# Attention, convolution and expert layers on one core: the order of work in the first period and in the last two groups

**Trace summary.** One profiled execution on the slowest core, in us unless ns is written; L12 is line 12 of the kernel. 1 busy time (PEld: TensorE's weight loads), 2 busy tenths in 40 slices (PEclk: granted clock), 3 DMA queues, 4 the chain that ended last, 5 costly groups with the idle time before them and its releaser, 6 DMA issues. The chain is left out here.

```text
span 385.5 us, 6136 instructions
## 1 busy us (share of the span) xinstructions
PE 356.7 (93%) x2160; PEld 313.0 (81%) x2160; DVE 281.3 (73%) x503; ACT 157.7 (41%) x309; POOL 160.6 (42%) x140
## 2 busy tenths in 40 slices
PE   3899789798999999999999999999999998999896
PEld 2599668686898988988898988888897986787695
DVE  2959998886669955988578956986578749784453
ACT  4645754463326322552337322662235224431400
POOL 4496655867348205660348106640237025510000
PEclk9999999989999999999999999999999998999999
DMA  8759104010342113310340123110350003203101
GB/s 278 284 121 301 26 27 138 4 24 2 109 113 57 26 51 103 118 27 0 109 159 11 20 62 101 54 28 0 111 163 18 11 27 111 82 2 85 51 29 54
DMA packets 23219, 29.88 MB, mean 78 GB/s; under 512 B 2464, under 2 KB 12832, under 8 KB 23200
## 3 DMA queue, kind: packets, MB, share of 16 engines
q1 hardware_dynamic: 22448, 28.18, 23.9%
q10 hardware_dynamic: 752, 1.45, 1.1%
HBM read 19.13 MB, written 8.39 MB: 71 GB/s over the span
## 5 line engine op out<-in xcount | busy, mean ns | idle before, releaser
L1013 POOL TENSOR_TENSOR soft<-soft,smx 128x512 f32<-128x512 f32 x32 | 33.7, 1052 | 48.2 <-DVE smx L1238 48.0
L1000 POOL TENSOR_TENSOR vdiag<-tmp,keep 128x1024 fp32r<-128x1024 f32 x8 | 15.8, 1972 | 90.9 <-PE aux L410 90.8
L766 ACT ACTIVATE soft<-soft 128x512 f32<-128x512 f32 x32 | 20.2, 631 | 65.1 <-POOL soft L1013 65.0
L1024 POOL TENSOR_TENSOR soft<-soft,srec 128x512 f32<-128x512 f32 x32 | 36.6, 1145 | 12.0 <-DVE srec L1245 11.5
L408 PE MATMUL feat<-y,wd 128*128 128x256 f32 x128 | 36.7, 287 | 0.0
L409 PE MATMUL feat<-y,wd 128*128 128x256 f32 x128 | 36.2, 283 | 0.0
L410 PE MATMUL feat<-c,wq 128*128 128x256 f32 x128 | 36.2, 282 | 0.0
L409 PE MATMUL feat<-c,wq 128*128 128x256 f32 x128 | 36.2, 282 | 0.0
L410 PE MATMUL feat<-y,wd 128*128 128x256 f32 x128 | 36.1, 282 | 0.0
L408 PE MATMUL feat<-c,wq 128*128 128x256 f32 x128 | 36.1, 282 | 0.0
L720 ACT ACTIVATE probsT<-soft 128x512 fp32r<-128x512 f32 x32 | 20.2, 638 | 28.6 <-DVE soft L1256 28.5
(11 more groups left out here) (235 smaller groups left out, 1121.3 us busy)
## 6 DMA issues: line engine op xcount, KB each, us to landing
xin<-swap SPq DMA_DIRECT2D x16, 256.0 KB, 2.6
x<-in_x SPq DMA_DIRECT2D x14, 256.0 KB, 2.7
swap<-x SPq DMA_DIRECT2D x14, 256.0 KB, 2.4
out<-x SPq DMA_DIRECT2D x14, 256.0 KB, 2.0
staging<-in_x SPq DMA_DIRECT2D x6, 512.0 KB, 4.6
kdiag<-kv_hl SPq DMA_DIRECT2D x60, 32.0 KB, 2.0
wq_raw<-in_wq SPq DMA_DIRECT2D x2, 512.0 KB, 8.6
wo_raw<-in_wo SPq DMA_DIRECT2D x2, 512.0 KB, 11.0
```

The lines of the kernel that those rows point to most:

```text
L766: act.activation(soft[:, p, :], soft[:, p, :], ACT.Exp).then_inc(s_exp, 1)
L1000: pool.tensor_tensor(vdiag[:, 0:2 * GB * 4 * HD].rearrange("p (n c d) -> p n c d", c=4, d=HD), vnat.rearrange("p (n e) -> p n e", e=2 * HD ...
L1013: pool.tensor_tensor(s, s, smx[:, p, :].unsqueeze(2).to_broadcast((P, 2 * HC, SEQ)), ALU.subtract).then_inc(s_sub, 1)
L1024: pool.tensor_tensor(s, s, srec[:, p, :].unsqueeze(2).to_broadcast((P, 2 * HC, SEQ)), ALU.mult).then_inc(s_norm, 1)
```

**Starting point.**

- time, median of 3 runs: 389.41 us (387.94 to 389.85)
- the profiled execution's own time: 387.27 us
- its span: 385.5 us
- TensorE matmul busy: 356.7 us, 93%
- VectorE busy: 281.3 us, 73%
- ScalarE busy: 157.7 us, 41%
- GpSimd busy: 160.6 us, 42%
- TensorE busy in 40 to 110 us: 61.2 of 70 us
- TensorE busy in 110 to 290 us: 178.0 of 180 us
- TensorE busy in 290 to 386 us: 86.6 of 96 us
- granted clock in 70 to 80, 80 to 90 and 320 to 330 us: 0.93, 0.90, 0.83

**Reference program.**

```python
def cond(x, emb, W0, b0, W1, b1, W2, b2, weight, bias_k):   # 8 mixing kernels, weighted per sequence
    h = gelu(gelu(emb @ W0 + b0) @ W1 + b1)
    att = softmax(h @ W2 + b2)                              # (64, 8)
    agg_w = einsum('bk,koi->boi', att, weight[..., 0])      # 32x32 over tokens, per sequence
    return einsum('boi,bih->boh', agg_w, x) + (att @ bias_k)[:, :, None]

def attn(h, Wq, Wkv, Wo):                                   # 32 query heads of 16, one k and v head
    q, k, v = h @ Wq, *split(h @ Wkv)
    s = einsum('bqhd,bkd->bhqk', q, k) * 16**-0.5 + alibi   # causal
    return einsum('bhqk,bkd->bqhd', softmax(s), v).reshape(b, s, 512) @ Wo

def cond2(x, c, weight, c_weight, bias):                    # 9 taps, 4 groups, over 512
    return conv1d(x, weight) + (c @ c_weight.T)[:, :, None] + bias[None, :, None]

def ffn(x, W_org, down, up, keys, Wq):                      # 8 experts of rank 64
    co = softmax((x.mean(1) @ Wq.T) @ keys.T / 128**0.5)
    return x @ W_org.T + einsum('be,bser,ero->bso', co, einsum('bsi,eir->bser', x, down), up)

x = x + attn(cond(x, ...), ...)
x = x + ffn(cond2(x, ...), ...)
```

**Modification.** On TensorE four matmuls that only filled time (`warm(4)`) are gone, the mixing product of group 2 stands ahead of the attention product of group 0, and the transposes of group 2 stand between its two halves; keys and the first scores come ahead of the output product. ScalarE, GpSimd, VectorE and the DMA queue are reordered to match. At the end the scores of group 7 stand within the rank-down product of group 5, the attention products and output products of groups 6 and 7 follow each other, and the convolution of group 7 stands within the rank-down product of group 6. `kdiag` and a new `x1_last` share memory, so that group 7 has its own residual buffer. In the loop only coef_exp, coef_2 and coef_3 are moved a little, and each score tile waits for its own transpose in place of all four.

TensorE in the diff:

```diff
-            pe.wait_ge(s_sub, PAIRS)
-            warm(4)
+            mix(2)
+
+            attend(0, 0)
+            c1_transpose(2)
+            attend(0, 1)
+            kv(2)
+            pe.wait_ge(o_hi, 2)
+            pe.wait_ge(o_lo, 2)
+            scores(1, 0)
+            scores(1, 1)
+            queries(2, 0)
+            split_ready("wo")
+            out_proj(0, 0)
+            out_proj(0, 1)
+            scores(1, 2)
+            scores(1, 3)
+            queries(2, 1)
+            mix(3)
+            queries(2, 2)
+            conv(0, 0)
+            pe.wait_ge(q_lo, 5)
+            conv(0, 1)
+            queries(2, 3)
+            split_ready("worg")
+            base(0, 0)
+            c1_transpose(3)
+            base(0, 1)
...
+            lora_down(a, 0)
+            lora_down(a, 1)
+            pe.wait_ge(s_bias, PAIRS * g)
+            scores(g, 0)
+            scores(g, 1)
+            lora_down(a, 2)
+            lora_down(a, 3)
+            scores(g, 2)
+            scores(g, 3)
+            lora_up(a, 0)
+
+            pe.wait_ge(s_bias, PAIRS * GROUPS)
             attend(b, 0)
             attend(b, 1)
-            lora_up(b - 1, 0)
+            lora_up(a, 1, (0,))
             out_proj(b, 0)
             pe.wait_ge(h_lo, 2 * b)
             out_proj(b, 1)
-            scores(g, 0)
-            scores(g, 1)
-            lora_up(b - 1, 1, (0,))
-            scores(g, 2)
+            attend(g, 0)
+            lora_up(a, 1, (1,))
+            attend(g, 1)
+            out_proj(g, 0)
+            pe.wait_ge(o_hi, 2 * NQ * GROUPS)
+            pe.wait_ge(o_lo, 2 * NQ * GROUPS)
             conv(b, 0)
-            lora_up(b - 1, 1, (1,))
             conv(b, 1)
-            scores(g, 3)
-            pe.wait_ge(out_add, NQ * b - 1)
+            out_proj(g, 1)
+            pe.wait_ge(out_add, NQ * a + 1)
             base(b, 0)
             pe.wait_ge(out_add, NQ * b)
             base(b, 1)
+            coef_scores(b)
             lora_down(b, 0)
             lora_down(b, 1)
-            coef_scores(b)
-            attend(g, 0)
-            pe.wait_ge(co_dve, CO * b + 4)
-            attend(g, 1)
+            conv(g, 0)
             lora_down(b, 2)
-            out_proj(g, 0)
-            out_proj(g, 1)
             lora_down(b, 3)
+            pe.wait_ge(h_lo, 2 * b + 1)
+            conv(g, 1)
             lora_up(b, 0)
-            conv(g, 0)
-            conv(g, 1)
-            lora_up(b, 1)
             base(g, 0)
             base(g, 1)
+            lora_up(b, 1)
             coef_scores(g)
```

The start and end of it elsewhere (VectorE, then the DMA queue):

```diff
+            mix_reduce(2, products)
             s_shifted(0, 0, True)
             s_maximum(0, 0)
...
                 if not first:
-                    dve.wait_ge(s_tr, PAIRS * g)
+                    dve.wait_ge(s_tr, PAIRS * (g - 1) + p + 1)
...
+            o_rest(b, 0)
+            s_total(g, 2)
+            s_transpose(g, 0, False)
+            o_rest(b, 1)
+            s_total(g, 3)
+            s_transpose(g, 1, False)
+            attn_residual(b, 0)
+            out_residual(a, 0)
+            s_transpose(g, 2, False)
+            s_transpose(g, 3, False)
+            attn_residual(b, 1)
+            probs_rest(g, 2)
+            probs_rest(g, 3)
+            o_rest(g, 0)
+            out_residual(a, 1)
+            xph_rest(b, 0)
```

```diff
+            sp.wait_ge(s_mm, PAIRS * GROUPS)
+            for q in range(NQ):
+                load_x1(g + 1, q)
             exchange(g)
-            store(g - 1, 0)
-            store(g - 1, 1)
             for q in range(NQ):
-                reload_x1(g + 1, q, g - 1)
+                store(g - 1, q)
```

More of the change, by code:

```diff
@@ L224, in build @@
         x1_in = [sem(f"x1_in{q}") for q in range(NQ)]
+        x1_last_in = [sem(f"x1_last_in{q}") for q in range(NQ)]
         k_spread = sem("k_spread")
@@ L288, in spread_k @@
             def spread_k(g):
[L290 to L293, removed]
+                if isinstance(g, int):
+                    sp.wait_ge(s_mm, PAIRS * g)
+                    sp.wait_ge(kv_hi, g + 1)
+                    sp.wait_ge(kv_lo, g + 1)
                 else:
@@ L356, in _ @@
             spread_k(1)
[L358 to L365, removed]
+            exchange(0)
+            load_x(4)
+            spread_k(2)
+            with sp.Fori(2, GROUPS - 3) as g:
+                for q in range(NQ):
+                    store(g - 2, q)
+                for q in range(NQ):
+                    reload_x1(g - 1, q, g - 2)
+                exchange(g - 1)
                 load_x(g + 3)
                 spread_k(g + 1)
-            front_and_back(1, first=True)
-            with sp.Fori(2, GROUPS - 3) as g:
-                front_and_back(g)
             g = GROUPS - 3
@@ L388, in _ @@
                 load_x1(g, q)
-            spread_k(g + 1)
+            sp.wait_ge(s_mm, PAIRS * GROUPS)
+            for q in range(NQ):
+                load_x1(g + 1, q)
             exchange(g)
-            store(g - 1, 0)
-            store(g - 1, 1)
             for q in range(NQ):
-                reload_x1(g + 1, q, g - 1)
+                store(g - 1, q)
             exchange(g + 1)
@@ L608, in _ @@
                 queries(1, c)
-            pe.wait_ge(s_sub, PAIRS)
-            warm(4)
-            def front_and_back(g, first=False, more=True):
+            mix(2)
[24 more added lines that the diff above has]
+            base(0, 1)
+            coef_scores(0)
+            split_ready("wd")
+            lora_down(0, 0)
+            lora_down(0, 1)
+            pe.wait_ge(q_lo, 6)
+            lora_down(0, 2)
+            lora_down(0, 3)
+            split_ready("wu")
+            lora_up(0, 0)
+            lora_up(0, 1)
+            with pe.Fori(2, GROUPS - 2) as g:
                 b = g - 1
-                if not first:
-                    pe.wait_ge(c1_hi, NQ * (g + 2))
-                    pe.wait_ge(c1_lo, NQ * (g + 2))
+                pe.wait_ge(c1_hi, NQ * (g + 2))
+                pe.wait_ge(c1_lo, NQ * (g + 2))
                 attend(b, 0)
                 attend(b, 1)
[L619 to L632, removed]
+                kv(g + 1)
+                pe.wait_ge(out_add, NQ * (b - 1) + 1)
+                out_proj(b, 0)
+                pe.wait_ge(out_add, NQ * b)
+                out_proj(b, 1)
                 scores(g, 0)
@@ L659, in front_and_back @@
                 lora_down(b, 3)
[L661 to L672, removed]
+                lora_up(b, 0)
+                lora_up(b, 1)
             g = GROUPS - 1
             b = g - 1
+            a = b - 1
+            pe.wait_ge(c1_hi, NQ * GROUPS)
+            pe.wait_ge(c1_lo, NQ * GROUPS)
+            attend(a, 0)
+            attend(a, 1)
+            kv(g)
+            pe.wait_ge(out_add, NQ * (a - 1) + 1)
+            out_proj(a, 0)
+            pe.wait_ge(out_add, NQ * a)
+            out_proj(a, 1)
+            scores(b, 0)
+            scores(b, 1)
+            queries(g, 0)
+            scores(b, 2)
+            scores(b, 3)
+            queries(g, 1)
+            queries(g, 2)
+            conv(a, 0)
+            pe.wait_ge(q_lo, 2 * g + 1)
+            conv(a, 1)
+            queries(g, 3)
+            base(a, 0)
+            base(a, 1)
+            coef_scores(a)
+            lora_down(a, 0)
[9 more added lines that the diff above has]
+            pe.wait_ge(s_bias, PAIRS * GROUPS)
             attend(b, 0)
             attend(b, 1)
-            lora_up(b - 1, 0)
+            lora_up(a, 1, (0,))
             out_proj(b, 0)
@@ L910, in _ @@
             split_weight("worg", 1)
+            q_split(1, 1)
+            c1_bias(2, 0)
+            c1_bias(2, 1)
             probs_split(0, 2)
-            q_split(1, 1)
             probs_split(0, 3)
+            c1_split(2, 0)
+            c1_split(2, 1)
+            o_split(0, 0)
+            o_split(0, 1)
+            x_split(3)
+            act.wait_ge(v_tr, 2)
+            act.wait_ge(k_spread, 16 * HC * 2)
+            kv_split(2)
             split_weight("worg", 2)
             split_weight("worg", 3)
-            front_and_back(1, first=True)
@@ L918, in _ @@
-            with act.Fori(2, GROUPS - 2) as g:
-                front_and_back(g)
-            front_and_back(GROUPS - 2, more=False)
+            split_weight("wd", 0)
+            split_weight("wd", 1)
+            exp(1, 0)
+            split_weight("wd", 2)
+            split_weight("wd", 3)
+            exp(1, 1)
+            for c in range(PH):
+                split_weight("wu", c)
+            act.wait_ge(s_mm, 2 * PAIRS)
+            q_split(2, 0)
+            xph_split(0, 0)
+            exp(1, 2)
@@ new lines, in _ @@
+            exp(1, 3)
+            xph_split(0, 1)
+            y_context(0, 0)
+            act.wait_ge(c1_mm, NQ * 4)
+            probs_split(1, 0)
+            y_split(0, 0)
+            c1_bias(3, 0)
+            y_context(0, 1)
+            probs_split(1, 1)
+            y_split(0, 1)
+            c1_bias(3, 1)
+            q_split(2, 1)
```

(222 more changed lines are left out.)

204 lines of the change are left out of this document (57 added, 147 removed).

**After the run.** Run time went down by 3.3%.

The changed kernel takes 375.56 us (median of 4 runs, 375.40 to 377.77) against 388.99 us before, taken beside it (387.94 to 389.85). The ratio is 0.9669, with a 95% interval from 0.9625 to 0.9713.

A forecast was written before the change was run, and what follows sets the result against it. TensorE was taken to bound the kernel, busy for 356.7 of 385.5 us. Some 4.5 us from period 1 and 3.5 us from the end, together 8 us off 389.4, gave 381.5 us, range 377 to 387.5 us.

The forecast's parts named there:

- The loop: Loop, 110 to 290 us: TensorE is busy for 178.0 of 180 us, so the small edits can bring almost nothing.
- Period 1: From attention of group 0 to that of group 1: about half of 9.3 us comes back, some 4.5 us.
- pool of 9.3 us: Early part: filler matmuls 1.9 us, waits of 1.1, 1.7, 1.0 and 1.9 us, and 1.7 us of lowered clock.
- The lowered clock: Behind the 1.9 us wait for y: clock at 0.93 and 0.90 in two 10 us stretches, 1.7 us of full speed.
- Mixing of group 2 in the filler's place: Ahead of attention of group 0: needed work replaces filler matmuls of 1.9 us, and transposes go into the second wait.
- The end: Behind 290 us: groups 6 and 7 in pairs hide the DRAM exchange behind the other group's products; 3.5 us back.
- pool of 7 us: Last part: waits for xphase of 3.2 us, lowered clock of 1.7 us and smaller waits, about 7 us together.
- the 1.7 of the sum: Last part of the kernel: clock at 0.83 in one stretch, counted as another 1.7 us.
- all three waits for the buffer `xphase`: Placed in the last part of the kernel: the longest is 1.8 us, the three add up to 3.2 us.
- The risk that was named: Attention of group 7 waits 5 us for softmax, clock falls, 392 us; chance of slower by over 0.5% is 0.06.

**Why the prediction was wrong.**

The direction was right, and the size was not: 381.5 us was forecast with a range from 377 us, and 375.56 us was measured, 13.4 us under 388.99. The main cause of the outcome is that TensorE, the engine that bounds the kernel, is held less by chains of work on VectorE and ScalarE, in three places that are independent of each other. Period 1 (from attention of group 0 to that of group 1) is 4.2 us shorter in the trace, the four loop periods behind it 2.4 us together, and the end, from attention of group 5 on, 5.2 us; 0.2 us comes from the start. That is the 12.0 us between the two spans. The other 1.4 us of the 13.4 are mostly that the profiled execution of the kernel before took 387.27 us, less than its median; they have no stage. Against the 8 us forecast the loop brought 2.4 us more and the end 1.7 us more, period 1 0.3 us less.

**The loop: this step failed.** The prediction said that the edits in the loop can bring almost nothing, as TensorE was busy for 178.0 of 180 us there. But the 2.0 us that it was idle were one wait in each period, 0.54, 0.55, 0.57 and 0.33 us, ahead of the rank-up product (the experts' last one), and were to be had at once; and the first matmul behind a wait shows 0.47 us and not 0.39, which counts as busy. The loop order alone, put into the kernel before, took 385.55 us against 388.45 and shortened the four periods by 2.87 us. The gate's last steps and the first scaling of the hidden values had stood behind 1.28 us of probabilities that weren't needed until the next period. In the changed kernel 2.4 us of this show, as the first loop period has a new wait of 0.45 us. The Trainium skill, page "Perfetto Trace Analysis", section "Identifying the Most-Contended Engine", says that the busy share of matmuls is not a good measure of how close TensorE is to its limit, because pipelined instructions look smaller in the trace. The trace agrees that the share misleads, but shows it the other way round, as instructions that look longer behind a wait: of the 2.87 us only 1.98 showed as idle time, and 0.89 lay in time that counts as busy, with as many matmuls before and after.

**Period 1: size nearly right, by luck, as the sources were others.** The prediction had 4.5 us, half of a pool of 9.3 us of filler matmuls, waits and lowered clock; the trace shows 4.2. Of its sources:

- The lowered clock (1.7 us of the pool) cost nothing there. It fell behind a wait of 1.92 us. With filler matmuls in that wait, in the kernel before, the clock stayed full, and the period took 55.51 us against 55.45: the wait ahead of the rank-up product grew from 1.78 to 3.34 us. VectorE's gate and hidden values set the end, whatever TensorE's pace.
- Mixing of group 2 in the filler's place brings nothing alone (388.26 us against 387.84), because it had stood in a wait for the attention result, and that wait of 2.08 us comes to light. In the changed kernel the keys and scores of the next groups stand there; with mixing put back behind attention it took 379.75 us, 4.2 more.
- The largest single part was not in the prediction. ScalarE's exponential for the gate stood behind four weight splits of 2.17 us, and VectorE waited 2.31 us for it. The splits moved to ScalarE's idle time in the kernel before gave 385.06 us against 388.26; period 1 was 2.4 us shorter, and another 0.85 us was a clock that happened not to fall at the end. Held in front of the exponential in the changed kernel they cost 2.8 us: the rank-up product began 2.05 us later, and the stage behind it, at a granted clock of 0.76, took 7.17 us in place of 5.55. There TensorE sets the end, and the lowered clock does cost time. The wait of 1.78 us ahead of the rank-up product was a row of the waits before and wasn't priced.

What is left of period 1, some 1.8 us (4.2 less 2.4), comes from mixing, keys and scores moved together: up to the base product (`x @ W_org` of the experts), ahead of which the splits change nothing (33.58 us with them moved in the kernel before, 31.98 with them held in the changed one), the changed kernel is 1.6 us faster (31.98 against 33.57). Keys and scores alone ahead of the output product weren't tried, so their share stays open. The 4.2 us of the mixing put back are no measure of its share, as that order is slower up to the base product (36.47 us) than the kernel before.

**The end: the direction of the mechanism was right, the term too small.** The prediction had 3.5 us for groups 6 and 7 worked on in pairs, half of a pool of 7 us; the stage from attention of group 5 to the end fell by 5.2 us, and with the old end alone put back the changed kernel took 381.01 us, 5.45 more. All the waits the pairs were to cover went (1.82, 0.20, 0.39, 0.76, 1.00 and 0.73 us, 4.9 together), and the new ones add up to 0.21 + 0.34 + 0.31 + 1.16 = 2.0 us. TensorE's idle time fell by 3.0 us in this stage, and its busy time by 2.2 us with the same 601 matmuls. Of the 2.2 us the clock is worth 0.9, not the 1.7 of the sum: with filler in the wait the stage between the last two attention products went from 34.16 to 33.25 us. The other 1.3 us of busy time were not taken apart. The prediction also laid all three waits for the buffer `xphase` (the convolution's input) at the end; one of them, 0.6 us, stood in period 1. How the pairs work is shown in part by a run with group 7's convolutions put back late: 375.55 us, no loss. So the convolutions' place is not what counts. In the trace group 7's residual is added at 325.7 and 332.4 us and its trip through DRAM is over before TensorE asks, where before the second was added at 351.1 us and convolved at 359.3.

**The risk that was named** was real and small: attention of group 7 waits for its softmax, for 1.16 us and not 5.

**What to carry to other kernels.**

Where one engine is the limit, look in each period for the last wait ahead of it, also when the engine shows 99% busy, and walk back along the engine that releases it: a short step of that chain that stands in an in-order queue behind work with slack (weight splits, probabilities for the next period) is the cheapest thing to move. A filler's or a mixing product's new place is worth only what the chain behind the old place allows, so try the move alone and undone, and take neither number for its worth without the stages: here alone it gave nothing, and undone it cost 4.2 us where the whole new order had gained 1.6 us in that stage. A lowered clock cost time only where TensorE, and not a chain beside it, set the end of the stage: nothing in one place of this kernel, 0.9 and 1.6 us in two others.

**What the runs showed of the hardware that had not been expected.**

Two instructions of VectorE that scale the gate's coefficients (64x32 elements) take 0.45 us together in the loop and 2.38 us in period 1, up to 1223 ns for one where the median is 208 ns. In that stretch GpSimd runs its 128x512 subtractions for the rank-up weight without a break, and beside the same two instructions in the loop it runs nothing. VectorE and GpSimd in the changed kernel:

```profile
83.90 2.38 DVE L1423 TENSOR_TENSOR coef<-co,comx 64x32 f32<-64x32 f32 x2
...
170.31 0.45 DVE L1423 TENSOR_TENSOR coef<-co,comx 64x32 f32<-64x32 f32 x2
```

```profile
81.19 5.05 POOL L1052 TENSOR_TENSOR wu<-wu_raw,wu 128x512 fp32r<-128x512 f32 x4
```

The Trainium skill, page "SBUF — State Buffer", section "Who interferes with whom", states that a VectorE instruction with two SBUF inputs contends with a GpSimd instruction that reads SBUF, and that the port pair is an exclusive lock. The trace fits: 1223 ns is about one of GpSimd's four instructions (5.05 / 4 = 1.26 us). The excess of 1.9 us (2.38 less 0.45) lies in the chain to period 1's rank-up product, which still waits 1.17 us in the changed kernel; no run took it away, so what it costs the kernel is not shown.

The clock did not fall behind every such wait. The wait of 1.8 us ahead of group 6's convolution was followed by a granted clock of 0.83 in the kernel before, but in the run with the splits moved early the same wait of 1.82 us stands in a stretch at 1.00, from 320 to 330 us, as it does in the run with only the mixing product of group 2 moved ahead. One wait of a given length doesn't tell whether the clock will fall.
